# Attention over four batches: the loop over the two middle batches written out on every engine

### Which function is being tuned?

```python
# x: (4, 1024, 128); 16 heads of 8
h = _layernorm(x, axis=-1) * (1 + ca) + sa
q, k, v = proj(Wq, bq), proj(Wk, bk), proj(Wv, bv)
scores = jnp.einsum('bhqd,bhkd->bhqk', q, k) * scale
attn = jax.nn.softmax(scores, axis=-1)
ctx = jnp.einsum('bhqk,bhkd->bhqd', attn, v)
x = x + ga * (ctx @ Wo + bo)
...
```

### Which lines change?

The loops over the middle batches become Python loops, so that the instructions of each batch stand in the program of each engine, with constants for the counts and addresses. `batch` itself is the same on every engine.

```diff
@@ sync
             batch(0, first=True)
-            with sp.Fori(1, B - 1) as b:
+            for b in range(1, B - 1):
                 batch(b)
@@ gpsimd
-            with pool.Fori(0, B - 1) as b:
+            for b in range(0, B - 1):
                 batch(b, False)
@@ scalar
             batch(0, first=True)
-            with act.Fori(1, B - 1) as b:
+            for b in range(1, B - 1):
                 batch(b)
@@ vector
             first_pass(0)
-            with dve.Fori(0, B - 1) as b:
+            for b in range(0, B - 1):
                 batch(b, False)
@@ tensor
             batch(0, first=True)
-            with pe.Fori(1, B - 1) as b:
+            for b in range(1, B - 1):
                 batch(b)
```

### What does the profiler show before the change?

The page is one execution under the profiler, slowest core; times in us unless marked ns, Lnnn a source line. Parts: engine busy times, 40 slices in busy tenths (PEclk is TensorE's granted clock), DMA queues, the critical chain, the costliest instruction groups (busy, mean ns, idle before and its releaser), DMA issues. The chain is left out here.

```text
span 1688.6 us, 30976 instructions
## 1 busy us (share of the span) xinstructions
PE 1465.1 (87%) x10846; PEld 612.5 (36%) x10846; DVE 1298.1 (77%) x1633; ACT 1215.4 (72%) x2149; POOL 424.4 (25%) x604
## 2 busy tenths in 40 slices
PE   6679999999899999966678999888999988989875
PEld 4212222222122222212345555455555544545542
DVE  4579999999899999906467887777878776877752
ACT  4428888888788888877457767777676776667742
POOL 3312000000000000002344344343443443334410
PEclk9859999999999999998789999999999999999996
DMA  3951111111111110012000000000000000000001
GB/s 113 277 162 33 33 33 33 33 33 33 33 33 33 36 36 14 20 42 71 1 1 1 1 2 1 1 0 0 1 2 1 1 2 2 1 2 1 1 13 37
DMA packets 37522, 49.55 MB, mean 29 GB/s; under 512 B 7779, under 2 KB 19213, under 8 KB 37261
## 3 DMA queue, kind: packets, MB, share of 16 engines
q1 hardware_dynamic: 37389, 47.74, 9.8%
HBM read 24.26 MB, written 23.07 MB: 28 GB/s over the span
## 5 line engine op out<-in xcount | busy, mean ns | idle before, releaser
L608 DVE TENSOR_REDUCE row_max<-ps_max 128x1 f32<-128x1024 f32 x512 | 603.0, 1219 | 40.1 <-PE ps_max L643 35.6
L580 ACT ACTIVATE probs<-ps_score 128x512 f32<-128x512 f32 x1024 | 528.8, 603 | 91.4 <-PE ps_score L670 91.2
L643 PE MATMUL ps_max<-k_stack,q_stack 48*128 48x512 bf16 x1024 | 352.5, 400 | 12.3 <-PEq L82 7.8
L670 PE MATMUL ps_score<-q_stack,k_stack 51*128 51x512 bf16 x1024 | 310.9, 386 | 36.3 <-ACT probs L580 24.7
L1538 POOL TENSOR_TENSOR turned<-unit,table 128x512 f32<-128x512 f32 x128 | 160.3, 1274 | 485.3 <-DVE unit L1452 485.3
L684 PE MATMUL ps_out<-probs,v_slots 128*16 128x512 f32 x2048 | 274.6, 603 | 0.0
L670 PEld LDWEIGHTS ps_score<-q_stack,k_stack 51*128 51x128 bf16 x1024 | 76.4, 94 | 365.7 <-ACT probs L580 320.0
L1475 DVE TENSOR_TENSOR turned<-turned,turn_sin 128x1024 f32<-128x1024 f32 x64 | 78.4, 1225 | 134.5 <-POOL turn_sin L1545 134.5
L1545 POOL TENSOR_TENSOR turn_sin<-unit,table 128x256 f32<-128x256 f32 x256 | 178.0, 730 | 0.0
L504 POOL TENSOR_TENSOR max_parts<-zeros,row_max 128x16 bf16<-128x16 f32 x32 | 7.4, 231 | 583.3 <-DVE row_max L608 583.3
L1214 PE MATMUL ps_qk<-wqkv,shifted 128*128 128x512 f32 x256 | 123.8, 607 | 4.2 <-DVE unit L1452 4.2
(11 more groups left out here) (162 smaller groups left out, 2238.0 us busy)
## 6 DMA issues: line engine op xcount, KB each, us to landing
part_rows<-qk_parts SPq DMA_DIRECT2D x48, 256.0 KB, 6.4
head_rows<-head_out SPq DMA_DIRECT2D x32, 256.0 KB, 2.1
q_stack<-part_rows SPq DMA_DIRECT2D x32, 192.0 KB, 3.6
k_stack<-part_rows SPq DMA_DIRECT2D x32, 192.0 KB, 4.3
x_tok<-in_L_attn_x_dram SPq DMA_DIRECT2D x8, 256.0 KB, 3.2
q_stack<-max_rows SPq DMA_DIRECT2D x128, 3.0 KB
numer<-head_rows SPq DMA_DIRECT2D x4, 512.0 KB, 5.0
denom<-head_rows SPq DMA_DIRECT2D x4, 512.0 KB, 6.5
```

Of the source, the lines that this page charges most:

```text
L580: nc.scalar.activation(probs[:, n % RING, h], ps_score[slot % BANKS][:, :], ACT.Exp, scale=ATT_SCALE).then_inc(bank_read, 1)
L608: nc.vector.tensor_reduce(row_max[:, c, q, h:h + 1], ps_max[k % 2][:, :, :].rearrange("p a k -> p (a k)"), AX.X, ALU.max).then_inc(max_tak ...
L643: mm = nc.tensor.matmul(ps_max[k % 2][:, half, :], t["q_stack"][rows, 2 * j + pair, q * P:(q + 1) * P], t["k_stack"][rows, 2 * j + pair, h ...
L670: nc.tensor.matmul(ps_score[slot % BANKS][:, :], t["k_stack"][rows, 2 * j + pair, k * P:(k + 1) * P], t["q_stack"][rows, 2 * j + pair, c * ...
```

### How long did it take before?

| | us |
|---|---|
| median of three runs | 1694.36 |
| profiled execution, its own time | 1690.39 |
| profiled execution, span | 1688.6 |
| TensorE matmul busy | 1465.1 (87%) |
| VectorE busy | 1298.1 (77%) |
| ScalarE busy | 1215.4 (72%) |
| `row_max` maxima on VectorE, 512 of 1219 ns | 603.0, with 40.1 idle before them |
| `probs` exponentials on ScalarE, 1024 of 603 ns | 528.8, with 91.4 idle before them |

### What was expected?

The prediction took VectorE and TensorE to share the limit in attention. From 1694.4 us it took 5 (about 4.9 at the seam, at most 1 in the loop's body), giving 1689.2 us, range 1686.0 to 1693.0.

### What happened to the run time?

New time over old: 0.9957, so close to no change.

| | kernel before | changed kernel |
|---|---|---|
| median of 11 runs, us | 1692.63 (1689.56 to 1695.75) | 1684.68 (1680.85 to 1690.40) |
| ratio, 95% interval | | 0.9957 (0.9943 to 0.9971) |
| profiled execution, span, us | 1688.6 | 1679.1 |
| instructions in the profile | 30976 | 28971 |

The changed kernel is 8 us faster by the medians, 5 to 10 us by the interval. The forecast was 1689.2 us, no less than 1686.0.

A forecast was written before the change was run, and what follows sets the result against it.

The forecast's parts named there:

- The seam: Attention, between batches 1 and 2: removing TensorE's jump back, which leaves VectorE idle 5.1 us, saves about 4.9 us.
- VectorE's jump back between batches 0 and 1: Attention loop, near 285 us: claimed to cost nothing that can be seen.
- The loop's body: Attention loop: counts held in constants may spare the engines some register work, at most 1 us.
- The step that failed: Stages after attention: they wait for the last group, so attention's gain reaches the total; no change of their own was counted.
- The rival of the forecast: New attention seams: fetching longer programs stalls straight code twice, adding 5 us, about 1699; slower by over 0.2%: chance 0.06.

### Why was the prediction wrong?

The forecast was 1689.2 us, from 1686.0 to 1693.0; 1684.68 was measured, against a kernel before at 1692.63. The direction was right, and so was the main cause that the forecast named. The size was off (5.2 us of gain forecast, 8.0 measured), and a part of the reckoning was missing.

**The seam: right.** The main cause of the gain is that TensorE and ScalarE no longer jump back between batches 1 and 2. In the kernel before, that branch took TensorE 3.58 us, its matmuls came back at 0.60 us instead of 0.39, and the time from one half group to the next was 24.9 us across the seam instead of 19.6 (24.2 and 23.9 in two more traces): 4.3 to 5.3 us, where 4.9 was forecast. The forecast put it down to TensorE's jump alone; in truth ScalarE's jump lay hidden under it. With TensorE alone written out 3.0 us of the seam stayed, and with both written out none. So the attention stage became 5.9 us shorter (means of three traces, the loop's body included). VectorE's jump back between batches 0 and 1 was rightly put at nothing, though it lies at 279.6 us and not near 285: with the loops of VectorE, GpSimd and SyncE alone kept, every step of the two middle batches took 19.60 us.

**The loop's body: under-sized.** The time of a half group falls from 19.67 to 19.60 us; over the 16 steps of batches 1 and 2 that is 1.2 us. The forecast allowed up to 1 us and took a few tenths, because stretches of 10 us are too coarse to see 0.4%. The loss belongs to TensorE's loop: with that loop alone written out the step was 19.60 us, with all the others written out 19.67. It is probably register work ahead of TensorE's waits: between 200 and 400 us the kernel before has this row in its list of waits, and the changed kernel has no such row.

```profile
PEld ps_score L656 <- issue: 2.8, 6, 0.5
```

**The step that failed: that the rest of the program stays as it is.** The forecast added up the attention stage alone and put the stages behind it at nothing, without a reason. Writing out one more batch lengthens TensorE's program from 15544 to 17295 instructions (counted in the compiled program) and shifts the transformer's loops in it; one of them, which had jumped back in 0.24 us, now takes 3.66. The 64 tiles of the transformer stage become 3.3 us longer (797.3 against 794.0, means of three traces), which gives back more than half of the 5.9 us won in attention. Of the 3.3 us, 1.7 stand in the three pairs of tiles around the jumps (96.8 against 95.2 us): the new slow jump costs 5.5 there, but the two old ones fell from 6.7 to 4.8 each (over 27.2), and at their new place a second pause that stood behind them, of 0.73 to 1.59 us, is gone. The other 1.6 were not traced further. That the place is the cause was shown: 41 idle instructions on TensorE put that jump back to 0.23 us, and 72 make all three jumps of the stage fast and the kernel 1672.5 us. What a slow jump does was shown too: the queue that brings in instructions moved 94 packets in the changed kernel and 68 when its three jumps were fast. This failed step alone would have made the kernel slower than forecast; it is not why the time came out lower.

The Trainium skill, Runtime: NRT & Kernel Launch, section Instruction fetch mechanics, states that TensorE holds 2048 instructions and most other engines 512, refilled in blocks of 256, and that a taken branch whose target is not in the current window of two such blocks has to wait for a fetch. The traces agree with the sizes where a loop is beyond them or well within: TensorE's attention loop (2528 instructions) and ScalarE's (622) were slow, VectorE's (266) and the transformer loop of ScalarE (185) were not. TensorE's of 1660 fits neither figure: it is longer than two blocks and shorter than 2048, and was slow or fast by its place.

**The rival of the forecast, that a longer program has to be fetched and stands at the new seams: wrong.** Straight code at the seam shows no pause, and with the transformer written out too the time was 1670.2 us.

**The size of the miss.** The measured time lies 4.5 us below the forecast. The sum started from 1694.36 us, the median of three executions, and eleven gave 1692.63: that is 1.7. Attention gave 5.9 us where 5.2 were counted: 0.7. The tiles work against these with 3.3, so about 5.4 us of the gain lie in neither stage.

**What stays open.** By three traces of each kernel the span falls by 5.1 us (1688.1 to 1683.0, means): 5.9 in attention, 3.3 given back in the tiles, and 2.5 before attention is in step, in its final part and behind the last tile, of which the start alone differs by up to 4.4 us between executions of one kernel. That these 5.1 us are nearly the forecast's 5.2 is luck. The timed medians fall by 8.0 us, and by 5.9 when repeated. Attention and tiles together explain 2.7 of that, and the intervals of both comparisons (4.9 to 9.6 and 4.2 to 9.5 us) lie above it. So 3 to 5 us of the timed gain are not assigned to any part: either something outside these two stages became faster, or the traced executions are not typical (those of the kernel before were 2.2 to 2.7 us below the medians of their comparisons). With all engines but TensorE written out the median also fell, by 3.7 us, with attention and tiles as before. No run decides this.

### What carries over to other kernels?

Look for the branch rows of each engine's sequencer: a jump back that takes 3 to 4 us instead of 0.2 cost 4 to 8 us in these stages, where TensorE is busy for nine tenths of the time or more, at each jump: the pause itself, and matmuls at the lower clock behind it. When a change lengthens a program that has loops further on, look at those loops too, and compare the branch rows of both traces; a few idle instructions put where the engine waits anyway can move a loop to a fast place (with 31 of them and no other change the kernel before took 1679.4 us instead of 1693.0). Writing the loop out removes the question: with the transformer's loops written out too the kernel took 1670.2 us.

### What did the runs show of the hardware?

- A taken branch on TensorE takes 0.21 to 0.25 us or 3.3 to 3.9 us, one not taken 0.08. The Trainium skill, Advanced Engine Details and Errata, section Control Flow Timing, has about 108 ns for a compare-and-branch; the slow case is far from it.
- For a loop of 1660 instructions the places 197, 205, 228, 239 and 6 (instructions ahead of it, less the largest multiple of 256) were fast and 133, 156 and 174 slow; at 174 a second pause of 0.73 to 1.59 us followed.
- Each slow jump back to that loop added 8 or 9 packets of 16 KB on an instruction queue (94 packets with three slow jumps, 85 with two, 68 with none); a fast one added none.
- ScalarE's slow jump does not show in its branch row (at most 45 ns), but in the 2.8 us to the next instruction of its sequencer.
- A semaphore increment on TensorE took 0.185 us (19.64 us for 106).
- Behind the pause at the seam the granted clock was 0.50 from 432 to 438 us, the lower of its two levels (1.2 GHz), and the matmuls there took 0.60 us instead of 0.39; behind the slow jumps of the transformer it was 0.50 for 3 to 10 us.
